# Causal attention: the transposes of the outputs stand two to three scores later in TensorE's order

## The chip, the cores and the metric

The kernel runs on one core of a Trainium2 chip. The metric is the time on the device of one execution, in microseconds; less is better. A core has engines with programs of their own, which meet at semaphores: TensorE (PE, matrix products into the accumulator memory PSUM), VectorE (DVE), ScalarE (ACT), GpSimd (POOL), and SyncE (SP), which issues transfers.

## The reference

A decoder of two layers on x of 2 x 1024 tokens with 256 features: window attention, cross attention and a mixture of experts in the first; causal attention, feed-forward attention to learned slots, cross attention and a mixture of experts in the second. The change touches the causal attention of 16 heads of 16 features:

```python
def causal_sdpa(q, k, v):
    T = q.shape[2]
    d = q.shape[-1]
    scores = jnp.einsum('bhqd,bhkd->bhqk', q, k) / jnp.sqrt(jnp.asarray(d, q.dtype))
    mask = jnp.tril(jnp.ones((T, T), dtype=bool))
    scores = jnp.where(mask, scores, jnp.asarray(-jnp.inf, q.dtype))
    attn = jax.nn.softmax(scores, axis=-1)
    return jnp.einsum('bhqk,bhkd->bhqd', attn, v)
```

## The kernel before

`causal_attention` is one stage of the program. It works off eight quads; a quad is four heads of one batch element (NQ = 8, Q4 = 4). For a quad it does this:

- Pieces. PE computes the scores with the queries on the partitions (L2101, and L2102 adds the causal mask on the diagonal) only to find each row's maximum. DVE reduces them (L2202). There are 22 pieces in a quad: 16 of one head each (tiles 7, 6, 5 and 4 of the queries, pieces 0 to 15), 4 of two heads (16 to 19) and 2 of four heads (20, 21).
- The maxima are split into two bf16 parts, transposed by PE (`turn_maxima`, L2108), copied out by DVE (L2214), and taken by two transfers to the rows under the queries.
- Scores. PE computes the scores again, transposed and less their maximum, keys on the partitions (L2130, L2133 for the mask), 38 per quad, into two PSUM banks (4 and 5) in turn. ACT takes the exponential of each (L2171) into SBUF. Score m waits until the exponential of score m - 2 is read out.
- Mixes. PE multiplies the exponentials with the values, 12 mixes per quad (L2145), four for the first 512 queries (half 0) and eight for the others (half 1), each half into a bank of its own (6 and 7). A column of ones in the values gives the softmax's sum.
- Outputs. When a half's mixes are done, ACT copies its bank to `t_oT` (`copy_o`, L2180); in ACT's order the copy stands behind the exponential of score 14 for half 0, and behind that of score 3 of the next quad for half 1. PE transposes the copy in four pieces (`turn_o`, L2114), and DVE divides by the sum (`outputs`: reciprocal L2221, product L2224) and so stores the result in `v_all`.

Pieces, `turn_maxima` and `turn_o` are the fills. They share two buffers of two PSUM banks each (0 and 1, 2 and 3) in turn, in the order of the list FILLS. `enter` makes a fill wait until the fill two before it was read by DVE:

```python
i = FILLS[kind, q, n]
reach(pe, taken, i - 1)
return 2 * (i % 2)
```

PE's order is a list, ORDER, sorted by a planned time in units of one quad. `when(q, m)` is the time of score m of quad q, from the summed costs that the planner gives ACT's exponentials; mixes stand two scores behind the last score of their group; the pieces are those of a coming quad, spread over the whole unit by DVE's costs. DVE takes the fills in the order of PE's. ACT's order is written out by itself.

Of the kernel before, what the change touches and what calls it, by code (L numbers as in the profile page):

```python
# [1930 lines left out]
def causal_attention(nc, sems, a, ident, ps, scratch, v_all, o_all, spare, wide, hand, tables_in):  # L1931
# [5 lines left out]
    NQ = B * DC * NU  # L1937
# [4 lines left out]
    HT = HALF // P  # L1942
# [3 lines left out]
    NGR = len(GROUPS)  # L1946
# [25 lines left out]
    def mix_after(g):  # L1972

        return LAST[g] + 2

    def when(q, m):
        return q + (score_at[m] if m < NSC else score_at[NSC - 1] + (m - NSC + 1) * 0.02)
    ORDER = [(when(q, m), 0, "score", q, m) for q in range(NQ) for m in range(NSC)]
    ORDER += [(when(q, mix_after(g)) + 1e-6 * (g + 1), 1, "mix", q, g) for q in range(NQ) for g in range(NGR)]
    ORDER += [(q - 1 - LEAD + piece_at[n] - dve_cost[n] / dve_cost.sum(), 2, "piece", q, n) for q in range(NQ) for n in range(len(PIECES))]  # L1980
    ORDER += [(q - LEAD + 0.09, 3, "turn_maxima", q, 0) for q in range(NQ)]
    ORDER += [(when(q, mix_after(NGR * (half + 1) // 2 - 1 if half else HT - 1)) + 0.1, 4, "turn_o", q, half) for q in range(NQ) for half in range(2)]
    ORDER.sort()
    FILLS = {(kind, q, n): i for i, (kind, q, n) in enumerate((kind, q, n) for _, _, kind, q, n in ORDER if kind in ("piece", "turn_maxima", "turn_o"))}
    MIXES = {(q, g): i for i, (q, g) in enumerate((q, n) for _, _, kind, q, n in ORDER if kind == "mix")}
# [887 lines left out]
def decoder(nc, a, out):  # L2873

    sems = Semaphores(nc)
    with ExitStack() as cx:
# [45 lines left out]
        with ExitStack() as hx:  # L2922
            with nc.sbuf_tensor("zeros", [P, XW], F32) as zeros, nc.sbuf_tensor("moments", [P, T, 2], F32) as moments, nc.sbuf_tensor("spread", [P, 3, T], F32) as spread:
# [32 lines left out]
                sems.next_stage()  # L2956
            tables_in = Signal(sems, "slot_tables_in", stages=2)
            causal_attention(nc, sems, a, ident, ps, scratch, v_all, v_all, spare, W[:, 0:EARLY], hand, tables_in)
            sems.next_stage()
        with nc.sbuf_tensor("x1_weights", [P, len(WEIGHTS), DC, D], F32) as weights:  # L2960
# [57 lines left out]
```

## Time and profile before

| | |
|---|---|
| median of 3 runs | 1689.75 us (1689.18 to 1693.12) |
| profiled execution | 1689.78 us, its span 1688.3 us |
| PE busy | 1498.0 us (89%) |
| DVE busy | 846.0 us (50%) |
| ACT busy | 702.4 us (42%) |
| scores L2130, exponentials L2171, maxima L2202, mixes L2145: busy | 114.8, 167.8, 177.5, 81.9 us |
| transposes L2114: 64, busy | 10.0 us |

The profile is of one execution. Times are microseconds from the start of its span. A row of the timeline has start, duration, engine, line, operation, the tiles written and read, the shape, and how many like it follow one another; in brackets stands how long the engine had been idle and what ended the wait. PEld is PE's load of weights. Durations of matmuls reach to the end of the result, so successive ones lie over each other: the distance of starts is what one costs PE. A row of the table of stretches has the stretch, its length, then the busy time of PE, PEld, DVE, ACT and POOL with the number of instructions, the granted clock of PE (1.00 is 2.4 GHz), the share of the DMA engines and GB/s.

### The profile page before, as it was taken

The page shows a single profiled execution, that of the slowest core. Times are in us where ns is not written, and L with a number is a line of the kernel's source. Part 1 is how long each engine was busy: PE and PEld are TensorE (multiplying, and loading weights), DVE is VectorE, ACT ScalarE, POOL GpSimd, SP SyncE. Part 2 cuts the span into 40 slices and gives each one's busy share as a digit, 9 for nine tenths or more (in the row PEclk, how much of TensorE's full clock was granted, in tenths as well). Part 3 has the DMA queues.
Part 4 walks back from the last instruction along what each step waited for, and adds up shares of the span by engine and source line. Part 5 has one row for each costly group of instructions (what it writes and reads, how often), then busy time and mean ns, then how long its engine had stood idle before and what let it go on. Part 6 is the DMA issues. An engine that isn't in the chain of part 4 may idle for free. (4 is left out here: it accounts for less than half of the span.)

```text
span 1688.3 us, 28994 instructions
## 1 busy us (share of the span) xinstructions
PE 1498.0 (89%) x9966; PEld 1147.6 (68%) x9966; DVE 846.0 (50%) x2047; ACT 702.4 (42%) x1129; POOL 500.2 (30%) x517
## 2 busy tenths in 40 slices
PE   7889839999997798999999889997897699999992
PEld 4568729999997574344444266665676599999992
DVE  3768743344342674867677065454356443323232
ACT  2235513444332564266666622221574331444442
POOL 4487553221222124100000021112376242122222
PEclk9899959999999898699999989998999799999996
DMA  9691152222222979122341060000000222233324
GB/s 275 242 335 57 63 203 51 37 38 39 39 36 29 346 224 145 44 39 40 53 63 39 2 274 1 1 0 9 1 2 1 113 77 86 37 48 48 48 47 113
DMA packets 101606, 141.16 MB, mean 84 GB/s; under 512 B 11133, under 2 KB 89419, under 8 KB 99147
## 3 DMA queue, kind: packets, MB, share of 16 engines
q1 hardware_dynamic: 87162, 120.59, 25.3%
q0 software_dynamic: 14304, 18.75, 6.8%
q8 instruction: 82, 1.34, 0.3%
q14 instruction: 58, 0.47, 0.1%
HBM read 73.25 MB, written 66.06 MB: 83 GB/s over the span
## 5 line engine op out<-in xcount | busy, mean ns | idle before, releaser
L2654 PEld LDWEIGHTS ps<-m_rowsT,v_all 128*128 128x128 f32 x2496 | 291.8, 194 | 16.6 <-DVE m_rowsT L2770 10.2
L2654 PE MATMUL ps<-m_rowsT,v_all 128*128 128x128 f32 x2496 | 299.7, 279 | 3.5 <-DVE m_rowsT L2766 3.5
L2664 PE MATMUL ps<-experts_w,m_hid 128*128 (+1 forms) x1064 | 245.4, 379 | 2.1 <-DVE m_out L2803 1.3
L2589 POOL DMA_INDIRECT sums<-m_out,m_rows x78 | 121.1, 1552 | 412.5 <-DVE m_out L2803 220.3
L2171 ACT ACTIVATE experts_w<-ps 128x512 f32<-128x512 f32 (+1 forms) x304 | 167.8, 574 | 134.1 <-PE ps L2133 93.4
L2202 DVE TENSOR_REDUCE t_nm<-ps 128x1 f32<-128x1024 f32 (+7 forms) x176 | 177.5, 1028 | 70.5 <-PE ps L2102 68.8
L2664 PEld LDWEIGHTS ps<-experts_w,m_hid 128*128 128x128 f32 x1064 | 194.8, 190 | 25.4 <-issue 2.9
L2709 ACT ACTIVATE v_all<-experts_w 128x2048 f32 x78 | 148.3, 1903 | 23.2 <-DMA experts_w<-in_w_L 20.3
L2788 DVE TENSOR_TENSOR m_hid<-ps,m_gate 128x512 f32<-128x512 f32 x55 | 38.0, 691 | 190.6 <-ACT m_gate L2718 190.5
L2130 PE MATMUL ps<-experts_w 98*128 98x512 bf16 (+3 forms) x384 | 114.8, 333 | 6.4 <-ACT experts_w L2171 4.3
L2101 PE MATMUL ps<-experts_w 96*128 96x512 bf16 (+3 forms) x384 | 108.6, 362 | 8.7 <-POOLq L2053 4.4
L2715 ACT ACTIVATE m_hid<-m_hid 128x1024 f32<-128x1024 f32 x39 | 41.2, 1057 | 174.4 <-DVE m_hid L2784 174.4
L2718 ACT ACTIVATE m_gate<-ps 128x512 f32<-128x512 f32 x55 | 32.8, 597 | 186.7 <-PE ps L2654 186.6
L2784 DVE TENSOR_TENSOR m_hid<-ps,m_b 128x1024 f32<-128x1024 f32 x39 | 47.8, 1225 | 111.2 <-PE ps L2654 111.2
L839 POOL TENSOR_TENSOR x_att<-x_att,x_top 128x1232 f32<-128x1232 f32 x32 | 73.1, 2285 | 60.7 <-ACT x_att L1226 55.2
L2130 PEld LDWEIGHTS ps<-experts_w 98*128 98x128 bf16 x384 | 36.9, 98 | 71.8 <-ACT experts_w L2171 59.9
L2145 PE MATMUL ps<-experts_w,t_vq 128*32 128x512 f32 (+3 forms) x768 | 81.9, 498 | 0.2 <-ACT experts_w L2171 0.2
L2346 PE MATMUL ps<-experts_w,e_rowsT 128*128 128x512 f32 (+1 forms) x192 | 79.1, 550 | 2.3 <-DVE e_rowsT L2410 1.7
L2374 ACT ACTIVATE e_probs<-ps,e_nmax 128x256 f32<-128x256 f32 (+1 forms) x32 | 25.4, 794 | 125.2 <-DVE e_nmax L2414 125.2
L2362 PE MATMUL ps<-experts_w 128*128 128x256 f32 x320 | 75.5, 383 | 1.1 <-DVE e_y L2425 1.0
L2070 POOL COPY t_vq<-v_all 128x128 f32<-128x128 f32 x32 | 9.4, 293 | 219.1 <-PE ps L2145 215.7
L2101 PEld LDWEIGHTS ps<-experts_w 96*128 96x128 bf16 x384 | 32.7, 102 | 52.1 <-DVE t_nm L2202 33.7
(409 smaller groups left out, 2638.9 us busy)
## 6 DMA issues: line engine op xcount, KB each, us to landing
queue_rows<-zeros SPq DMA_DIRECT2D x16, 2080.0 KB, 19.0
experts_w<-in_w_L SPq DMA_DIRECT2D x8, 2048.0 KB, 14.6
experts_w<-in_w_L SPq DMA_DIRECT2D x9, 1536.0 KB, 14.6
m_rows<-queue_rows SPq DMA_DIRECT2D x78, 130.0 KB, 2.1
experts_w<-q_parts SPq DMA_DIRECT2D x48, 128.0 KB, 4.7
experts_w<-k_parts SPq DMA_DIRECT2D x48, 128.0 KB, 7.5
v_all<-sums SPq DMA_DIRECT2D x8, 512.0 KB, 7.0
q_parts<-d_part_q SPq DMA_DIRECT2D x4, 768.0 KB, 8.0
```

The lines of the kernel that those rows point to most:

```text
L839: pool.tensor_tensor(att[:, m, :, 0:S2], att[:, m, :, 0:S2], top[:, m, :].unsqueeze(2).broadcast_to((P, H, S2)), ALU.subtract).then_inc(lo ...
L2101: last = nc.tensor.matmul(ps[:, at, off:off + hi - lo], qk[0:NR, h, t * P:w], kk[0:NR, h, lo:hi], start=True, stop=hi < w)
L2130: last = nc.tensor.matmul(ps[:, 4 + n % 2, k * w:(k + 1) * w], ks[q % SLOTS][0:NRS, h, t * P:(t + 1) * P], qs[q % SLOTS][0:NRS, h, lo:lo + w],
L2145: last = nc.tensor.matmul(ps[32 * h:32 * h + 32, 6 + half, lo:HALF], vq[q % NU][:, t, h, :], pT[:, (q * NGR + g) % NB, h, lo:HALF], start= ...
L2171: nc.scalar.activation(pT[:, (q * NGR + g) % NB, heads[0]:heads[-1] + 1, lo:HALF], ps[:, 4 + n % 2, 0:len(heads) * (HALF - lo)].rearrange( ...
L2202: nc.vector.tensor_reduce(nm[:, q % 2, heads[0]:heads[-1] + 1, t], src, AX.X, ALU.max, negate=True).then_inc(taken.sem, 1)
L2346: last = nc.tensor.matmul(scores(l, m)[:, lo:lo + w], rowsT[:, m % R, k, :], KEYS[l][:, k, lo:lo + w], start=(k == 0), stop=(k == DC - 1))
L2362: last = nc.tensor.matmul(ps[:, 6, 0:D], pT[:, m % R, c * P:(c + 1) * P], VALUES[l][:, c, :], start=(c == 0), stop=(c == CHUNKS[l] - 1))
L2589: pool.indirect_dma_start(sums, bass.IndirectOffsetOnAxis(ap=rows[:, r % NB, :].bitcast(U32)[:, D:D + 1], axis=0), out[:, (lead + r) % 3, ...
L2654: last = nc.tensor.matmul(ps[:, 2 + 2 * m + c // 4, (c % 4) * P:(c % 4 + 1) * P], entering, row, start=(k == 0), stop=(k == DC - 1))
L2664: last = nc.tensor.matmul(ps[:, 1, 0:D], hid[:, n % 2, c * P:(c + 1) * P], leaving, start=(c == 0), stop=(c == FC - 1))
L2709: nc.scalar.activation(enterw[:, r % 2, :], W[:, bass.ds(e * WE, IN)], ACT.Copy).then_inc(weights_ready.sem, 1)
```

## The change

The planned time of `turn_o` gets 0.17 of a quad's unit added in place of 0.1. Nothing else is edited.

```diff
-    ORDER += [(when(q, mix_after(NGR * (half + 1) // 2 - 1 if half else HT - 1)) + 0.1, 4, "turn_o", q, half) for q in range(NQ) for half in range(2)]
+    ORDER += [(when(q, mix_after(NGR * (half + 1) // 2 - 1 if half else HT - 1)) + 0.17, 4, "turn_o", q, half) for q in range(NQ) for half in range(2)]
```

PE's order at the first of two places, the transposes of half 1 of the former quad; the first two rows are score 4. Before:

```order
L2130 MATMUL ps<-experts_w 128x384
L2133 MATMUL ps<-t_causalT,t_identb 128x128
L2114 MATMUL ps<-ident,t_oT 128x128 x4
L2101 MATMUL ps<-experts_w 128x512
L2101 MATMUL ps<-experts_w 128x256
L2102 MATMUL ps<-t_causal,t_identb 128x128
L2130 MATMUL ps<-experts_w 128x384
L2133 MATMUL ps<-t_causalT,t_identb 128x128
L2145 MATMUL ps<-experts_w,t_vq1 32x512 x4
```

And now, from score 5 on (score 4 and piece 9 stand ahead of it as one sees them before, without the transposes between):

```order
L2130 MATMUL ps<-experts_w 128x384
L2133 MATMUL ps<-t_causalT,t_identb 128x128
L2145 MATMUL ps<-experts_w,t_vq1 32x512 x4
L2130 MATMUL ps<-experts_w 128x384
L2133 MATMUL ps<-t_causalT,t_identb 128x128
L2101 MATMUL ps<-experts_w 128x512
L2101 MATMUL ps<-experts_w 128x256
L2102 MATMUL ps<-t_causal,t_identb 128x128
L2130 MATMUL ps<-experts_w 128x384
L2133 MATMUL ps<-t_causalT,t_identb 128x128
L2114 MATMUL ps<-ident,t_oT 128x128 x4
L2130 MATMUL ps<-experts_w 128x256
```

The transposes (L2114) stood between score 4 and piece 9. Now piece 9, score 5, mix 0, score 6, piece 10 and score 7 stand ahead of them, and score 8 and piece 11 behind.

PE's order at the second place, the transposes of half 0 of the same quad; the first rows are the end of piece 16. Before:

```order
L2101 MATMUL ps<-experts_w 128x512
L2102 MATMUL ps<-t_causal,t_identb 128x128
L2114 MATMUL ps<-ident,t_oT 128x128 x4
L2130 MATMUL ps<-experts_w 128x512
L2145 MATMUL ps<-experts_w,t_vq0 32x512 x4
L2130 MATMUL ps<-experts_w 128x512
L2101 MATMUL ps<-experts_w 128x512
L2102 MATMUL ps<-t_causal,t_identb 128x128
L2101 MATMUL ps<-experts_w 128x512
L2102 MATMUL ps<-t_causal,t_identb 128x128
L2130 MATMUL ps<-experts_w 128x512 x2
```

And now, from score 16, which follows piece 16 directly:

```order
L2130 MATMUL ps<-experts_w 128x512
L2145 MATMUL ps<-experts_w,t_vq0 32x512 x4
L2130 MATMUL ps<-experts_w 128x512
L2101 MATMUL ps<-experts_w 128x512
L2102 MATMUL ps<-t_causal,t_identb 128x128
L2101 MATMUL ps<-experts_w 128x512
L2102 MATMUL ps<-t_causal,t_identb 128x128
L2130 MATMUL ps<-experts_w 128x512
L2114 MATMUL ps<-ident,t_oT 128x128 x4
L2130 MATMUL ps<-experts_w 128x512
L2101 MATMUL ps<-experts_w 128x384
```

The transposes stood between piece 16 and score 16. Now score 16, mix 4, score 17, piece 17 and score 18 stand ahead of them, and score 19 and piece 18 behind.

DVE's order changes with the fills. One piece of the difference, of one quad's unit (L2202 are the maxima of pieces, L2221 and L2224 the outputs):

```order
-L2202 TENSOR_REDUCE t_nm<-ps 128x1 x7
+L2202 TENSOR_REDUCE t_nm<-ps 128x1 x9
 L2221 RECIPROCAL t_inv<-ps 128x16
 L2224 TENSOR_TENSOR v_all<-ps,t_inv 128x4x64
-L2202 TENSOR_REDUCE t_nm<-ps 128x1 x7
-L2202 TENSOR_REDUCE t_nm<-ps 128x2
+L2202 TENSOR_REDUCE t_nm<-ps 128x1 x5
+L2202 TENSOR_REDUCE t_nm<-ps 128x2 x2
 L2221 RECIPROCAL t_inv<-ps 128x16
 L2224 TENSOR_TENSOR v_all<-ps,t_inv 128x4x64
-L2202 TENSOR_REDUCE t_nm<-ps 128x2 x3
+L2202 TENSOR_REDUCE t_nm<-ps 128x2 x2
```

The first outputs come two pieces of one head later, the second ones one piece of two heads later. Fifteen of the sixteen `turn_o` are moved in this way; that of the last quad's half 1 stays the last entry of the list.

## Rows read from the trace of the kernel before

**Rows 1.** Busy time, clock and transfers by stretch; the second is one quad's period.

```profile
700.00:706.00 6.00, 5.95 (x23) 2.77 (x22) 4.63 (x5) 2.47 (x5) 0.00 (x0) 0.50 0.00 0
...
770.51:804.68 34.17, 32.91 (x270) 14.43 (x266) 23.89 (x30) 21.90 (x40) 1.18 (x4) 1.00 0.34 48
```

**Rows 2.** Line of the transposes: what ended PE's idle time before them.

```profile
  DVE t_nm L2202: 10.0, 13
...
  ACT t_oT L2180: 8.7, 16
```

**Rows 3.** Timeline of ACT and DVE, first place.

```profile
772.17 1.96 DVE L2202 TENSOR_REDUCE t_nm<-ps 128x1 f32<-128x896 f32 x2 [1.03 <-PE ps L2102]
...
772.45 1.26 ACT L2171 ACTIVATE experts_w<-ps 128x512 f32<-128x512 f32 x2
...
773.60 0.59 ACT L2180 ACTIVATE t_oT<-ps 128x512 f32<-128x512 f32 x1
...
775.85 0.96 DVE L2202 TENSOR_REDUCE t_nm<-ps 128x1 f32<-128x768 f32 x1
...
777.32 2.05 DVE L2202 TENSOR_REDUCE t_nm<-ps 128x1 f32<-128x768 f32 x2 [0.51 <-PE ps L2102]
```

**Rows 4.** Timeline of PE, first place.

```profile
773.10 0.34 PE L2130 MATMUL ps<-experts_w 98*128 98x384 bf16 x1
...
774.34 0.63 PE L2114 MATMUL ps<-ident,t_oT 128*128 128x128 f32 x4 [0.84 <-ACT t_oT L2180]
...
774.80 0.49 PE L2101 MATMUL ps<-experts_w 96*128 96x512 bf16 x2
...
775.19 0.33 PE L2130 MATMUL ps<-experts_w 98*128 98x384 bf16 x1
...
776.73 0.49 PE L2101 MATMUL ps<-experts_w 96*128 96x512 bf16 x2
...
777.83 0.49 PE L2101 MATMUL ps<-experts_w 96*128 96x512 bf16 x2
```

**Rows 5.** Timeline of PE, second place.

```profile
783.76 0.38 PE L2101 MATMUL ps<-experts_w 96*128 96x512 bf16 x1
...
784.67 0.63 PE L2114 MATMUL ps<-ident,t_oT 128*128 128x128 f32 x4 [0.19 <-ACT t_oT L2180]
...
785.13 0.38 PE L2130 MATMUL ps<-experts_w 98*128 98x512 bf16 x1
...
786.67 0.38 PE L2101 MATMUL ps<-experts_w 96*128 96x512 bf16 x1
...
787.22 0.69 PE L2130 MATMUL ps<-experts_w 98*128 98x512 bf16 x2
...
787.74 0.33 PE L2101 MATMUL ps<-experts_w 96*128 96x384 bf16 x1
```

**Rows 6.** Timeline of ACT and DVE, second place.

```profile
782.88 1.15 ACT L2171 ACTIVATE experts_w<-ps 128x512 f32<-128x512 f32 x2 [0.41 <-PE ps L2130]
...
784.52 1.23 DVE L2202 TENSOR_REDUCE t_nm<-ps 128x2 f32<-128x1024 f32 x1 [0.29 <-PE ps L2102]
...
785.55 0.60 ACT L2171 ACTIVATE experts_w<-ps 128x512 f32<-128x512 f32 x1 [0.54 <-PE ps L2130]
...
787.42 2.09 DVE L2202 TENSOR_REDUCE t_nm<-ps 128x2 f32<-128x1024 f32 x2 [1.01 <-PE ps L2102]
```

**Rows 7.** Timeline of ACT and PE, both places of the last period.

```profile
941.07 1.73 ACT L2171 ACTIVATE experts_w<-ps 128x512 f32<-128x512 f32 x3
...
943.90 0.33 PE L2130 MATMUL ps<-experts_w 98*128 98x384 bf16 x1
...
948.53 2.84 ACT L2171 ACTIVATE experts_w<-ps 128x512 f32<-128x512 f32 x5 [0.65 <-PE ps L2133]
...
952.47 0.38 PE L2130 MATMUL ps<-experts_w 98*128 98x512 bf16 x1
...
954.86 0.88 PE L2130 MATMUL ps<-experts_w 98*128 98x512 bf16 x2 [0.47 <-ACT experts_w L2171]
```

## The prediction

> **What bounds the stage.** The change touches one stage, causal attention, from 701 to 972 us, so I went to its trace by stage, then by line, then instruction by instruction. I call the 34 us in which one quad's scores are worked off a period, and number scores 0 to 37, mixes 0 to 11 and pieces 0 to 21 as the code does; in a period the pieces are those of the next quad.
>
> The table by period [rows 1] shows TensorE (PE) busy for 32.91 of 34.17 us with the clock at 1.00 (2.4 GHz), VectorE (DVE) 23.89 and ScalarE (ACT) 21.90. PE's own order therefore sets the pace, and time is lost where PE stands. The view of the transposes' line [rows 2] gives two releasers of the idle time before the 64 transposes: DVE's maxima with 10.0 us in 13 cases, ACT's copy of the outputs with 8.7 us in 16. These lie over each other (one is the weight load's idle time, the other the matmul's). In the one period that I read, the maxima had long been read and the copy was what ended last. Both places of a transpose show it:
>
> First place (half 1 of the former quad, behind score 4). ACT ran the exponentials of scores 2 and 3 until 772.45 + 1.26 = 773.71, then the copy until 773.60 + 0.59 = 774.19 [rows 3]. The transposes started at 774.34 after 0.84 us of idle PE [rows 4]. Score 5 behind them needs only the exponentials of score 3, ready since 773.71, but started at 775.19.
>
> Second place (half 0 of the same quad, behind piece 16). The transposes started at 784.67 after 0.19 us of idle time, score 16 at 785.13 [rows 5]; its exponentials of score 14 were ready at 782.88 + 1.15 = 784.03 [rows 6].
>
> **What the change does, step by step.** Fifteen of sixteen transposes move (the last of all stays last): seven at the first place (periods 1 to 7), eight at the second (periods 0 to 7). No instruction is added. The four transposes cost PE 0.46 us, from their start to that of score 16 [rows 5], wherever they stand. DVE's reciprocal and multiplication move with them, behind piece 10 and behind piece 17. ACT's, GpSimd's and the DMA queues' orders stay. What changes is what PE waits for:
>
> *a. The wait for the copy goes.* At its new place three scores have passed since the copy, so it is done.
>
> First place: piece 9 may start when the maxima of piece 7 are read, the first of the two reductions that fill 772.17 to 774.13 [rows 3], so at about 773.3; it takes 774.80 to 775.19 = 0.39 us [rows 4], and score 5 can follow at 773.71 + 0.06 = 773.77. (The 0.06 us from a finished producer to PE is my choice: score 4 started at 773.10 [rows 4], 0.05 us behind the exponentials of score 2, which end at 772.45 + 0.60 = 773.05 with the duration of that shape [rows 3, 6]; the transposes stood 0.15 us behind the copy, 774.34 - 774.19.) Score 5 thus comes 775.19 - 773.77 = 1.42 us sooner. Mix 0, score 6 and piece 10 keep their distances behind it, so piece 10 starts at 776.73 - 1.42 = 775.31.
>
> Second place: piece 16 needs 0.55 us of PE, read from piece 17, which has the same shape (786.67 to 787.22) [rows 5]. Score 16 starts at 783.76 + 0.55 = 784.31 instead of 785.13, and piece 17 equally 0.82 us sooner, at 785.85.
>
> *b. A wait for DVE comes.* The pieces, the transposes of the maxima and those of the outputs share two PSUM buffers in turn: fill i waits until fill i-2 is read. Before, the piece behind the transposes had them and the piece ahead of them as neighbours, and PE passed the old wait while it stood for the copy. Now piece 11 is two fills behind piece 10, and piece 18 two behind piece 17.
>
> First place: the maxima of piece 10 started 777.32 - 776.73 = 0.59 us behind it [rows 3, 4] and take 0.96 us, the row of the same shape at 775.85 [rows 3]. Unshifted, piece 11 could start at 777.32 + 0.96 + 0.06 = 778.34, 0.51 us behind its old start of 777.83. With the shift of 1.42 that is 776.92, 0.91 us sooner. PE itself would be there earlier: 777.83 - 776.73 + 0.46 = 1.56 us behind piece 10, at 776.87.
>
> Second place: the maxima of piece 17 started at 787.42 and take 1.23 us, as those of piece 16 [rows 6]; unshifted, piece 18 could start at 787.42 + 1.23 + 0.06 = 788.71, 0.97 us behind 787.74 [rows 5]. With the shift of 0.82 it is 0.15 us late. PE would be ready at 785.85 + 1.07 + 0.46 = 787.38, so it stands for half a microsecond before piece 18; scores 20 and on, and mix 5, are queued behind it, and ACT waits for them. The following fill (piece 19 behind the transposes) needs only DVE's two short operations, long done.
>
> *c. Nothing else moves.* From piece 12 on (and from piece 19) each instruction stands in the old order with the old neighbours, so a shift is carried on whole. The quads' loads and the lowered maxima were no releaser of PE in these rows.
>
> *d. The last period has no pieces*, so b is missing. Exponentials of score 3 end at 941.07 + 1.73 = 942.80, score 5 can start at 942.86 instead of 943.90: 1.04 us. Exponentials of score 14 end at 948.53 + 2.84 = 951.37, score 16 can start at 951.43 instead of 952.47: 1.04 us. The transposes then stand before scores 8 and 19, where PE idles for ACT anyway (0.47 us before score 19 [rows 7]), which hides their 0.46.
>
> Sum: 6 x (0.51 - 1.42) = -5.46; 7 x (0.97 - 0.82) = +1.05; last period -2.08. Together -6.5 us. The profiled execution took 1689.78 us (1688.3 of it span), the median of the runs is 1689.75, so the same sum holds for both: **1683.2 us**, 0.39% less. A measurement of this kernel can tell about 0.3% (5.1 us) from no change, so the forecast is only 1.5 us beyond that bound.
>
> Bounds of the unknown costs. With a lag of 0.15 us in place of 0.06 the terms are 6 x (0.60 - 1.33) + 7 x (1.06 - 0.82) - 1.90 = -4.6 (1685.2); with none, 6 x (0.45 - 1.48) + 7 x (0.91 - 0.82) - 2.20 = -7.8 (1682.0). I keep 0.06, since the waits in question are of score 4's kind. If b did not bind at all, the second place would gain 787.74 - 787.38 = 0.36 in place of losing 0.15, seven times: 1679.7. If a saved nothing, it is the rival of the other sign below.
>
> **A rule that speaks against it.** The clock stood at 1.00 in each whole period although PE waited 0.84 us at one point of it [rows 1, 4]; the new wait before piece 18 is shorter than that one. The Trainium skill, TensorE: Matmul & The Clock Gate, section "A second HAM failure mode: psum-queue depth-cycling", tells of a kernel whose PE idled briefly between groups of matmuls while it went through its PSUM banks, and whose clock fell and rose again and again. By that rule the stage would be slower; the trace here does not agree, since the same pattern with a longer wait kept its clock.
>
> **The rivals.**
>
> *Only part is kept, no change to be told.* The shifts a1 = 1.42 and a2 = 0.82 rest on the next thing not being late. The total is 6(0.51 - a1) + 7(0.97 - a2) - 2.08. If the maxima of piece 17 are delayed, say because DVE still has the outputs or an earlier piece, a2 falls; at 0.4 the total is -3.6 (1686.2), at 0 it is -0.8 (1689.0). For it: DVE is busy 70% of a period. Against: DVE had been idle 1.01 us before those maxima. A second way to the same result is the clock elsewhere: the stage runs at 1.2 GHz at its start (23 matmuls in 6 us, against 270 in 34.17, or 47 in 6, at full clock [rows 1]), so 4 us more at 1.2 GHz anywhere cost 2 us and hide the margin. The three runs of before lie 3.9 us apart. Chance 0.28, 1684.7 to 1692.
>
> *The saved wait was not the real one, and the new one is: slower.* If score 5 and score 16 did not come sooner (ACT, not the copy's place, being what holds them), a1 = a2 = 0 and the reading two fills back stays: +0.51 six times, +0.97 seven times, nothing in the last period: +9.9, 1699.7 us. The waits of b cost 6 x 0.51 + 7 x 0.97 = 9.9 us, the shifts give 6 x 1.42 + 7 x 0.82 + 2.08 = 16.3; so the sign turns where less than three fifths of the shifts is had. For it: ACT is the releaser before score 19 too [rows 7]. Against: ACT's rows end at 773.71 and 784.03, well before the old starts. Chance 0.04.
>
> *The clock falls at the new waits.* At 1.2 GHz PE does half as much in a microsecond [rows 1]. Three microseconds of it in each of eight periods would cost 12 us: 1695. Chance 0.02, since the longer wait of before did not do it.
>
> *The wait of b is milder:* 1679.7 as worked out above. Chance 0.04.
>
> **Numbers.** The forecast itself has 0.62, with its own range 1681 to 1684.7. The range of 8 in 10 goes from 1680.0, near the case without b, to 1687.2, which takes in most of the partial case. Faster by over 0.3%: 0.62 + 0.04 = 0.66. Within: 0.28. Slower: 0.06.
>
> **What the profile after should show.** A full period of 33.4 us (34.17 - 0.91 + 0.15), and the last 2.1 us shorter. No idle PE before the transposes with ACT's copy as releaser; instead about 0.05 us before piece 11 and 0.5 us before piece 18, released by DVE's maxima. Score 5 starts 3.3 us behind score 0 instead of 4.7. If score 5 comes sooner but the period is not shorter, look before piece 11 and piece 18: step b was too small. If the wait before piece 18 is missing, b was too large. If the stage is 6.5 us shorter and the whole is not, the clock of another stage took it.

## The result, and the profile after

Six runs of the changed kernel took 1680.63 us (median; 1678.14 to 1682.39), six of the kernel before 1688.6. The ratio is 0.9948 (95% interval 0.9936 to 0.996). Two repetitions with more runs of the kernel before gave 0.9936 (0.9917 to 0.9956) and 0.9962 (0.9943 to 0.9982). The kernel is faster. 1683.2 us was forecast: the measured time lies 0.4 us below the forecast's own range (1681 to 1684.7) and inside the range of 8 in 10 (1680.0 to 1687.2). The forecast ratio (0.9961) lies just outside the first interval, outside the second and inside the last. Both places moved by three scores (5 to 7 and 16 to 18), where the title says two to three.

The table of stretches of the kernel after has the first six microseconds of the stage, period 0, a full period and the last one to the transposes' last start; the second row of [rows 1] answers to the third here.

```profile
700.00:706.00 6.00, 5.92 (x31) 2.61 (x32) 5.09 (x6) 2.93 (x6) 0.00 (x0) 0.68 0.00 0
701.33:735.25 33.92, 32.98 (x255) 14.42 (x254) 24.02 (x29) 21.35 (x39) 0.00 (x0) 0.96 0.01 2
768.57:801.88 33.31, 32.59 (x270) 14.39 (x266) 23.80 (x30) 21.80 (x40) 1.17 (x4) 1.00 0.34 50
933.63:962.35 28.72, 24.72 (x196) 8.28 (x193) 1.36 (x4) 21.58 (x42) 0.00 (x0) 1.00 0.00 1
```

The same stretches of the kernel before:

```profile
701.28:736.34 35.06, 34.40 (x255) 15.03 (x253) 24.01 (x29) 21.34 (x39) 0.00 (x0) 0.92 0.01 2
939.86:970.64 30.78, 24.82 (x196) 8.15 (x193) 1.37 (x4) 21.79 (x42) 0.00 (x0) 1.00 0.00 1
```

A full period fell from 34.17 to 33.31 us, the last by 2.06 us. Period 0 fell by 1.14 us with a clock of 0.96 in place of 0.92: in this execution PE came to 2.4 GHz sooner, in instructions that the change doesn't touch (the clock is 1.00 from 708 us on in both profiles, the first transposes come at 716).

The first place, timeline of PE, then of ACT, of PE's weight loads and of DVE, kernel after (answers to [rows 3, 4]):

```profile
771.15 0.34 PE L2130 MATMUL ps<-experts_w 98*128 98x384 bf16 x1
...
771.39 0.49 PE L2101 MATMUL ps<-experts_w 96*128 96x512 bf16 x2
...
771.82 0.34 PE L2130 MATMUL ps<-experts_w 98*128 98x384 bf16 x1
...
773.37 0.49 PE L2101 MATMUL ps<-experts_w 96*128 96x512 bf16 x2
...
773.98 0.61 PE L2114 MATMUL ps<-ident,t_oT 128*128 128x128 f32 x4
...
774.97 0.50 PE L2101 MATMUL ps<-experts_w 96*128 96x512 bf16 x2
```

```profile
770.50 1.26 ACT L2171 ACTIVATE experts_w<-ps 128x512 f32<-128x512 f32 x2
```

```profile
774.97 0.11 PEld L2101 LDWEIGHTS ps<-experts_w 96*128 96x128 bf16 x2 [0.27 <-DVE t_nm L2202]
```

```profile
773.96 0.96 DVE L2202 TENSOR_REDUCE t_nm<-ps 128x1 f32<-128x768 f32 x1 [0.91 <-PE ps L2102]
```

Score 5 starts 0.67 us behind score 4 (771.15), where it was 2.09 (773.10 to 775.19 in [rows 4]): 1.42 us sooner, as worked out. It now starts 0.06 us after the exponentials of scores 2 and 3 end at 770.50 + 1.26 = 771.76. Piece 11 starts at 774.97, 0.05 us after the maxima of piece 10 were read at 773.96 + 0.96 = 774.92. Measured from score 4 it comes 3.82 us behind instead of 4.73: 0.91 us sooner.

The second place, timeline of PE and then of DVE, kernel after (answers to [rows 5, 6]). The last row of PE is score 20.

```profile
780.92 0.38 PE L2101 MATMUL ps<-experts_w 96*128 96x512 bf16 x1
...
781.47 0.38 PE L2130 MATMUL ps<-experts_w 98*128 98x512 bf16 x1
...
783.01 0.38 PE L2101 MATMUL ps<-experts_w 96*128 96x512 bf16 x1
...
783.78 0.60 PE L2114 MATMUL ps<-ident,t_oT 128*128 128x128 f32 x4
784.22 0.38 PE L2130 MATMUL ps<-experts_w 98*128 98x512 bf16 x1
785.04 0.34 PE L2101 MATMUL ps<-experts_w 96*128 96x384 bf16 x1 [0.44 <-DVE t_nm L2202]
...
785.50 0.38 PE L2130 MATMUL ps<-experts_w 98*128 98x512 bf16 x1
```

```profile
783.76 1.23 DVE L2202 TENSOR_REDUCE t_nm<-ps 128x2 f32<-128x1024 f32 x1 [0.86 <-PE ps L2102]
```

Score 16 follows piece 16 after 0.55 us (781.47 - 780.92), where it was 1.37. Piece 18 waits for the maxima of piece 17, read at 784.99, and starts 4.12 us behind piece 16, where it was 3.98. That is the loss of 0.15. Score 20 then comes 0.46 us behind piece 18. In the kernel before it came 0.55 behind (788.29 - 787.74), since it waited for ACT; the row of PE's weight loads there shows that wait:

```profile
788.28 0.10 PEld L2130 LDWEIGHTS ps<-experts_w 98*128 98x128 bf16 x1 [0.22 <-ACT experts_w L2171]
```

The view of the transposes' line of the kernel after (answers to [rows 2]) has one wait left, that of the last transposes, which don't move (the first row is their weight load, the second their matmul):

```profile
  issue: 1.0, 1
  ACT t_oT L2180: 0.8, 1
```

### The profile page after: what moved, and what is told of

It reads as the page before. It is cut to its first block and busy times, and to the rows that moved or that the text cites. A ratio compares the mean times of both kernels' runs of the same rounds, so it can differ in the third digit from the quotient of the medians.

```text
span 1681.0 us, 28994 instructions
## 1 busy us (share of the span) xinstructions
PE 1496.0 (89%) x9966; PEld 1148.4 (68%) x9966; DVE 846.4 (50%) x2047; ACT 701.6 (42%) x1129; POOL 500.2 (30%) x517
## 5 line engine op out<-in xcount | busy, mean ns | idle before, releaser
L2202 DVE TENSOR_REDUCE t_nm<-ps 128x1 f32<-128x1024 f32 (+7 forms) x176 | 177.5, 1029 | 69.9 <-PE ps L2102 68.3
```

The lines of the kernel that those rows point to most:

```text
L2202: nc.vector.tensor_reduce(nm[:, q % 2, heads[0]:heads[-1] + 1, t], src, AX.X, ALU.max, negate=True).then_inc(taken.sem, 1)
```

## The experiments

Theory A: the effect is the sum of waits inside the stage, the copy's wait taken away and a wait for the fill two before put in its place. Theory B: something else adds to it. Theories C and D, on the comparison itself and on the other stages, come up at `same`. Each experiment shows its stretch of one full period, from the first exponential of the third quad to that of the fourth, by the table of stretches; with the kernel before that stretch is 34.17 us, with the changed one 33.31.

**again and again2: the changed kernel, unedited.**

> The changed kernel once more, unedited. In its first profile the attention stage from the first score to the last transposes took 961.02 - ... = 8.3 us less than before, of which the full periods give 0.853 us each, six times, the last period 2.07 us, and period 0 gives 1.14 us, where TensorE's clock rose 3.1 us sooner than before. Theory A (the waits): periods 1 to 6 are shorter by 0.85 us each and the last by 2.07 again; period 0 by the order alone is about even; the stage gains 7.2 us, and the kernel about 7.2 us (ratio 0.9957). Theory B (something outside the waits adds to it): the median gains 8.8 us or more again (ratio 0.9948).

> The changed kernel a third time, in one call with the kernel before compared to itself. Theory A: periods of 33.31 us, the stage 7.1 us shorter, and the time beyond that follows the time at 1.2 GHz: at the same total of it, 7 us faster than before. Theory B: more than 8.8 us at the same total.

Ratios 0.9936 (0.9917 to 0.9956) and 0.9962 (0.9943 to 0.9982). By the median `again` gained 9.1 us, which meets the mark of theory B (8.8 or more), while its stage gained the 7.1 that follow from theory A; `again2` gained 6.5 us at the same time at 1.2 GHz as the kernel before (187.5 and 187.8 us, worked out as below), which fits theory A. So the waits make the gain of the stage, and something outside them added to the whole in `again`; the part on the clock below takes this up. First the period of `again`, then period 0 and the stage from the first exponential to the end of the last transposes:

```profile
772.65:805.95 33.30, 32.58 (x273) 14.40 (x265) 23.78 (x30) 21.79 (x40) 1.18 (x4) 1.00 0.35 50
704.41:739.33 34.92, 34.00 (x261) 14.93 (x259) 23.86 (x28) 21.35 (x39) 0.00 (x0) 0.93 0.01 2
704.41:966.51 262.10, 251.47 (x2016) 107.91 (x2014) 160.28 (x199) 173.13 (x320) 7.09 (x24) 0.99 0.25 38
```

And the stage of the kernel before:

```profile
702.06:736.89 34.83, 34.16 (x261) 14.89 (x259) 23.78 (x28) 21.34 (x40) 0.00 (x0) 0.93 0.01 2
702.06:971.27 269.21, 253.65 (x2016) 107.91 (x2014) 160.77 (x199) 173.96 (x320) 7.04 (x24) 0.99 0.24 37
```

With the clock at 0.93 in period 0 in both, the stage is 7.11 us shorter; period 0 itself is longer by 0.09 us. (Period 0 is no sharp measure: in two other profiles with the old order of PE it took 34.79 and 34.41 us, also with 0.93.) In the first profile of the kernel after the stage took 260.87 us and in `again2` 261.09, both with 0.97 in period 0. The expectation of `again` begins with a difference left unfinished; its terms are the ones that count.

**first_only: only half 1 moves.**

```diff
-    ORDER += [(when(q, mix_after(NGR * (half + 1) // 2 - 1 if half else HT - 1)) + 0.1, 4, "turn_o", q, half) for q in range(NQ) for half in range(2)]
+    ORDER += [(when(q, mix_after(NGR * (half + 1) // 2 - 1 if half else HT - 1)) + (0.17 if half else 0.1), 4, "turn_o", q, half) for q in range(NQ) for half in range(2)]
```

> Only the transposes of half 1 move (0.17); those of half 0 stay at 0.1. Theory A (the two places are independent, the first gives the gain): a full period takes 34.17 - 0.90 = 33.27 us, slightly less than with both moved (33.31), the last period is 1.04 us shorter, the kernel 6.4 us faster (ratio 0.9962). Rival (both places share the gain about evenly, as 16 transposes each lose a wait for the copy): a full period of about 33.7 us and 4 us in all.

```profile
768.71:801.98 33.27, 32.81 (x273) 14.36 (x265) 23.70 (x30) 21.79 (x41) 1.18 (x4) 1.00 0.33 50
```

A period of 33.27 us, as theory A has it: the first place alone gives all of the gain of a full period, and the rival (33.7) falls. The stage is 6.5 us shorter (262.71), near the 6.4 expected. The kernel gained more: ratio 0.9937 (0.992 to 0.9954) where 0.9962 was expected.

**second_only: only half 0 moves.**

```diff
-    ORDER += [(when(q, mix_after(NGR * (half + 1) // 2 - 1 if half else HT - 1)) + 0.1, 4, "turn_o", q, half) for q in range(NQ) for half in range(2)]
+    ORDER += [(when(q, mix_after(NGR * (half + 1) // 2 - 1 if half else HT - 1)) + (0.1 if half else 0.17), 4, "turn_o", q, half) for q in range(NQ) for half in range(2)]
```

> Only the transposes of half 0 move (0.17); those of half 1 stay at 0.1. Theory A (the wait of piece 18 for the maxima of piece 17 takes the 0.82 us back and 0.15 more; 0.10 of it returns at score 20): a full period takes 34.17 + 0.05 = 34.22 us, the last period is 1.04 us shorter, the kernel within 1 us of before. Rival (the copy's wait is simply gone): a full period is 0.36 us shorter, the kernel 3.5 us faster.

```profile
769.73:803.94 34.21, 32.69 (x273) 14.46 (x265) 23.98 (x30) 21.91 (x40) 1.19 (x4) 1.00 0.34 48
```

34.21 us: no gain in a full period, 0.04 lost. The rival (33.81) falls. The stage is only 0.68 us shorter (268.53), but the kernel was not within 1 us of before, as expected; it came out at 0.996 (0.9943 to 0.9977). More on that below.

**second_mix: half 0 behind mix 4.** The planned time 0.11 moves only the transposes of half 0, two scores less far.

```diff
-    ORDER += [(when(q, mix_after(NGR * (half + 1) // 2 - 1 if half else HT - 1)) + 0.1, 4, "turn_o", q, half) for q in range(NQ) for half in range(2)]
+    ORDER += [(when(q, mix_after(NGR * (half + 1) // 2 - 1 if half else HT - 1)) + 0.11, 4, "turn_o", q, half) for q in range(NQ) for half in range(2)]
```

> Planned time 0.11: the first place stays as before (behind score 4), only the transposes of half 0 move, behind mix 4. Theory A (a transposing fill two behind a long maxima, as the neighbours of before have it, brings no wait; the gain is the wait for the copy): a full period of 34.17 - 0.35 = 33.82 us, the last period 0.58 us shorter, the stage 3.0 us. That is 0.39 us per period better than second_only, whose transposes stand two scores later (34.21). Rival (the later the better at this place): a full period of 34.2 us or more.

```profile
771.83:805.66 33.83, 32.76 (x273) 14.50 (x265) 24.00 (x30) 21.78 (x40) 1.18 (x4) 1.00 0.34 49
```

33.83 us against 34.21 with the later place, and the rival (34.2 or more) falls. With the transposes behind mix 4 the fill two before piece 18 is the transposes, which DVE reads early; with the later place it is piece 17, whose maxima take 1.23 us. PE shows no idle time before piece 18 in `second_mix`; so the later place costs 0.38 us more. Ratio 0.9963 (0.9947 to 0.998).

**behind_mix and behind_mix2: both places behind a mix (0.13).**

```diff
-    ORDER += [(when(q, mix_after(NGR * (half + 1) // 2 - 1 if half else HT - 1)) + 0.1, 4, "turn_o", q, half) for q in range(NQ) for half in range(2)]
+    ORDER += [(when(q, mix_after(NGR * (half + 1) // 2 - 1 if half else HT - 1)) + 0.13, 4, "turn_o", q, half) for q in range(NQ) for half in range(2)]
```

> Both transposes at 0.13, which puts them behind mix 0 and behind mix 4: two scores instead of three to four pass, and the piece behind the transposes again has them and the piece ahead as neighbours in the two buffers. Theory A (the fill two back sets the loss): no wait before piece 18, score 19 and on come 0.35 us sooner than before; piece 11 at the first place 0.95 us sooner; a full period of 34.17 - 1.30 = 32.87 us. The last period gains about 1.15 us. Kernel 9.3 us faster than before (ratio 0.9945). Rival (the farther behind the copy, the better): worse than the changed kernel, a full period above 33.31 us.

> The kernel with both transposes at 0.13 a second time. Theory A (the stage is the effect): full periods of 32.90 us as in its first profile, the stage 8.9 to 10.1 us shorter by whether TensorE's clock rises early in period 0, the kernel about 9 us faster (ratio 0.9945), with a time beyond that only as far as the time at 1.2 GHz is less. Theory D (something beyond the stage that the variants do away with for good): 0.992 or lower again at the same time at 1.2 GHz.

```profile
767.02:799.92 32.90, 32.67 (x273) 14.47 (x265) 23.80 (x30) 21.68 (x41) 1.18 (x4) 1.00 0.33 50
```

32.90 us, 0.41 less than the changed kernel, in both; the rival (above 33.31) falls, and in its stage (259.12 and 259.11 us) this is the best of all versions tried. The ratios were 0.9913 (0.9889 to 0.9938), beyond the 0.9945 expected, and 0.9946 (0.9932 to 0.9961). The stage is the same in both, so it isn't what parts them; the time at 1.2 GHz, worked out as below, was 175.3 us in the first and 187.2 in the second.

**read_more_after and read_more_before: one more reduction ahead of the maxima of piece 17.** Its value is overwritten by the one that follows.

```diff
+                if n == 17:
+                    nc.vector.tensor_reduce(nm[:, q % 2, heads[0]:heads[0] + 1, t], src[:, 0:1, :], AX.X, ALU.max)
+                    dve.drain()
                 nc.vector.tensor_reduce(nm[:, q % 2, heads[0]:heads[-1] + 1, t], src, AX.X, ALU.max, negate=True).then_inc(taken.sem, 1)
```

> The changed kernel, with one more reduction by VectorE (128x512, one head of piece 17) ahead of the maxima of piece 17; its value is overwritten. Theory A (piece 18 waits for the maxima of piece 17, two fills back, and nothing hides them): the period grows by the whole of the addition, 0.6 to 0.7 us, to about 33.95 us. Rival (piece 18 waits for something else): the period stays at 33.31.

> The kernel before, with the same additional reduction ahead of the maxima of piece 17. Theory A (there the fill behind piece 17 is piece 18, which needs only the transposes ahead, and piece 19 comes 1.8 us later): the period stays at 34.17 us within 0.1. Rival (VectorE's total work sets the period): it grows by 0.6 us here too.

The period with the addition in the changed kernel, then PE's row of piece 18 there:

```profile
771.00:805.08 34.08, 32.59 (x273) 14.39 (x265) 24.49 (x31) 21.80 (x41) 1.17 (x4) 1.00 0.36 49
```

```profile
787.70 0.34 PE L2101 MATMUL ps<-experts_w 96*128 96x384 bf16 x1 [1.21 <-DVE t_nm L2205]
```

And in the kernel before:

```profile
772.93:807.09 34.16, 32.90 (x273) 14.42 (x265) 24.57 (x31) 21.89 (x40) 1.17 (x4) 1.00 0.31 48
```

Each ran once. DVE is busy some 0.7 us more in both. The changed kernel's period grows by 0.77 us, the whole of the addition (the maxima of piece 17 start 0.76 us behind the added reduction; 0.6 to 0.7 had been expected), and the wait before piece 18 grows from 0.44 to 1.21; the kernel before doesn't notice (34.16). The wait that the change put in is this one, and DVE's total work is not what counts.

**copy_early: the copy moves instead of the transposes.**

```diff
-                    if q and m == 3:
+                    if q and m == 2:
                         copy_o(q - 1, 1)
-                    if m == mix_after(HT - 1) + 2:
+                    if m == mix_after(HT - 1) + 1:
                         copy_o(q, 0)
```

> The transposes stay where they were before (0.1); instead ScalarE makes both copies one exponential sooner, behind score 13 and behind score 2 of the next quad. Theory A (the lateness of the copy is what PE stood for): at the first place score 5 comes about 0.59 us sooner, at the second score 16 0.36 us; a full period of 34.17 - 0.95 = 33.2 us, kernel some 7 us faster than before, with no new wait for VectorE since the order of the fills is the old one. Rival (the place of the transposes in PE's order itself is what counts, for instance because they part piece 9 from score 4): a full period of 34.1 us or more.

```profile
766.42:799.62 33.20, 32.78 (x273) 14.38 (x265) 23.90 (x30) 21.72 (x41) 1.17 (x4) 1.00 0.34 50
```

33.20 us, as expected, and the rival (34.1) falls: with the transposes where they were, the gain comes too. Timeline of PE, scores 4 and 5 and then piece 16 and score 16:

```profile
768.47 0.34 PE L2130 MATMUL ps<-experts_w 98*128 98x384 bf16 x1
...
769.95 0.33 PE L2130 MATMUL ps<-experts_w 98*128 98x384 bf16 x1
...
778.52 0.38 PE L2101 MATMUL ps<-experts_w 96*128 96x512 bf16 x1
...
779.53 0.38 PE L2130 MATMUL ps<-experts_w 98*128 98x512 bf16 x1
```

Score 5 comes 1.48 us behind score 4 instead of 2.09, score 16 1.01 behind piece 16 instead of 1.37: 0.61 and 0.36 us, together the 0.97 of the period. The stage is 7.3 us shorter (261.93). Ratio 0.9929 (0.9906 to 0.9952).

**copy_early_mix: both, 0.13 and the earlier copy.**

> Copies one exponential sooner and the transposes at 0.13, behind mixes 0 and 4. Theory A: the copy is no longer waited for at 0.13 already, so its being earlier gives nothing more: a full period as with 0.13 alone, 32.87 us, within 0.1. Rival (each later exponential waits for the copy, and scores for it): another 0.2 us or more per period, either way.

```profile
770.45:803.87 33.42, 32.95 (x273) 14.46 (x265) 23.79 (x30) 21.71 (x40) 1.17 (x4) 1.00 0.32 50
```

Here I was wrong: 33.42 us, 0.52 more than with 0.13 alone, and the rival had it. Score 5 in this kernel, timeline of PE, and before it ACT's:

```profile
772.33 0.59 ACT L2180 ACTIVATE t_oT<-ps 128x512 f32<-128x512 f32 x1
772.81 1.58 ACT L2171 ACTIVATE experts_w<-ps 128x512 f32<-128x512 f32 x3
```

```profile
773.47 0.34 PE L2130 MATMUL ps<-experts_w 98*128 98x384 bf16 x1 [0.20 <-ACT experts_w L2171]
```

The copy now stands ahead of the exponential of score 3, for which score 5 waits, and pushes it back. With the transposes out of the way this exponential is what PE is waiting for. Score 5 comes 0.98 us behind score 4 (772.49) where it is 0.66 in `behind_mix`, and score 16 0.75 behind piece 16 where it is 0.56: 0.32 and 0.19 us, together the 0.5 of the period. Ratio 0.9962 (0.9948 to 0.9977).

This is also the only profile in which the clock fell in the last period, which took 32.07 us against 29.77 in `behind_mix`:

```profile
938.88 0.34 PE L2130 MATMUL ps<-experts_w 98*128 98x384 bf16 x1 [0.59 <-ACT experts_w L2171]
```

```profile
940.00:944.00 4.00, 3.79 (x28) 1.85 (x23) 0.68 (x2) 1.14 (x3) 0.00 (x0) 0.66 0.00 0
```

PE had waited 0.23 us and then 0.59 us for ACT shortly before. The kernel before waited 0.83 us at the same place of its last period and kept 1.00, so the cause isn't shown.

**same: the kernel before compared with itself.**

> The kernel before, unedited, taken as the one to be compared. All variants so far came out 2 to 6 us further below the kernel before than their attention stage is shorter; second_only most of all (stage 0.7 us shorter, kernel 6.8 us faster). Theory A (the stage is the whole effect, the rest is how much time TensorE happens to spend at 1.2 GHz in other stages, which differs from batch to batch): this run may come out a few us off as well, and its profile has the full periods of 34.17 us. Theory C (the comparison itself favours whatever is compared): its ratio is 0.997 or lower. Theory D (the kernel before is slowed in other stages by something that the variants do away with): its ratio is 1.000 within 0.001 and its time at 1.2 GHz that of before, 189 us.

Ratio 0.9999 (0.9987 to 1.0012). Theory C falls; the comparison favours nobody. The mark of theory D was met, with 1.000 and 189.0 us at 1.2 GHz; that of theory A (a few us off) was not. `behind_mix2`, made to part them, came out at 0.9946 and not at D's 0.992. Neither theory is shown.

## Why the prediction was right or wrong

*a, the waits for the copy.* Right to the hundredth: score 5 came 1.42 us sooner, score 16 0.82 (1.37 - 0.55). `copy_early` shows that the copy was the cause, `first_only` that a full period's gain comes from the first place. The lag of 0.06 us, which the prediction had chosen from one pair of rows, is the one that these waits showed: 0.06, 0.05 and 0.05 us before score 5, piece 11 and piece 18.

*b, the wait for the fill two before.* Right: piece 11 comes 0.91 us sooner, piece 18 0.14 later (4.12 - 3.98), and `read_more_after` with its counterpart shows the cause. The idle time before piece 18 reads 0.44 us, half a microsecond was forecast. Before piece 11 PE stood longer than the 0.05 us forecast: its weight load was idle for 0.27 us. The forecast had added the transposes' 0.46 us to an old distance that held a wait of score 8 (777.48, 0.20 behind the mask of score 7), and the two now lie over each other. The sum isn't touched, since the maxima set the start of piece 11.

*c, "nothing else moves".* This is the step of the sum that failed. Score 20 had waited for ACT in the kernel before; behind the later piece 18 it waits no longer, which gives back 0.09 us in every period with pieces. The shift at the second place is 0.05 us, not 0.15; `second_only` shows it alone (34.21). Periods 1 to 6 gained 0.85 us each instead of 0.76, period 0 lost 0.09 (`again`) instead of 0.15: 0.6 us in all.

*d, the last period.* Right: 2.06 us measured against 2.08.

So the stage gained 7.1 us where 6.5 was forecast. The rest of what was measured lies outside the stage, in a term that the sum had put at nothing: the clock elsewhere. The time that a run spends at 1.2 GHz is worked out as its span x (1 - granted clock) x 2. Over 67 runs of the kernel before, on four chips, it was 188.7 us in the mean, at 1691.3 us; over the 19 runs of the changed kernel 184.2 us, at 1682.2 us. I reckon half of this time as lost, an estimate; over the 67 runs the whole time rose by 0.56 us for each microsecond of it. Half of the 4.5 us between the two kernels is 2.3 us, and 9.1 - 2.3 = 6.8 us is left, near the stage's 7.1. Taken batch by batch it leaves 5.6 us (`again`) and 6.0 (`again2`), so this accounting is good to about a microsecond. At `second_only` (12 runs: 174.2 us at 1.2 GHz, 1684.2 us) it leaves 7.1 - 7.3 = nothing, and its stage is 0.7 us shorter. One of the places where the clock differs is the cross attention, 180 us behind the end of the stage. The table of stretches there, of the kernel before and of `second_only`:

```profile
1151.27:1196.27 45.00, 35.48 (x185) 23.35 (x184) 21.47 (x51) 8.80 (x15) 10.28 (x20) 0.85 0.04 9
```

```profile
1149.13:1194.13 45.00, 32.91 (x187) 21.91 (x187) 22.36 (x48) 11.28 (x21) 13.82 (x21) 0.96 0.05 9
```

Such a stretch is not the same in every profile of one kernel: the changed kernel had 0.85, 0.96 and 0.85 there in its three, the kernel before 0.89 in its second. And the time at 1.2 GHz differs ahead of the stage too, where no edit reaches: from 5 us to the start of the stage it is 107.9 us in the first profile of the kernel before, 107.3, 107.7 and 103.6 in the three of the changed one, and 100.9 in `second_only`, summed over stretches of 5 us.

The prediction had the clock elsewhere only as something that hides the gain; it added to it instead, by some 2 us as estimated. That part of the measured time is luck as far as the prediction goes. In all nine comparisons of a kernel with another order that have several runs and the clock of both, the time at 1.2 GHz was below that of the kernel before in the same batch, by 0.2 to 14.3 us; compared with itself the kernel before had 189.0 us, 1.2 more. That speaks against mere chance, but `behind_mix2`, `copy_early_mix` and `again2` lay within 2 us of it (187.2, 188.9 and 187.5). The cause stays open.

*The rivals.* Of the slower one, the waits for VectorE were real and cost what was said, but the shifts were had in full, so it did not decide. The partial one and the milder wait fall with the same rows; the second way to the partial one, more time at 1.2 GHz elsewhere, went the other way. The clock did not fall at the new waits: 1.00 in each full period, with 0.44 us of idle time before piece 18. The Trainium skill, TensorE: Matmul & The Clock Gate, section "A second HAM failure mode: psum-queue depth-cycling", tells of a clock that falls and rises again while PE idles briefly between groups of matmuls. The full periods of this stage don't show it, before or after: 1.00 with 0.84 and 0.44 us of idle PE.

## What to carry to other kernels

When a step moves in an in-order queue, price it as two numbers read from the trace: how much sooner the steps behind its old place can start, and when the buffer that the step behind its new place needs is read. Where two buffers are used in turn the new neighbours decide. A fill waits for the reading of the fill two before it: here a wait came up when that was a piece whose maxima take 1.23 us, and none when it was the transposes. And look whether another wait stands nearby, since it takes or gives back a part. Of two cures for one wait (moving the waiter, moving the work waited for) both together were worse by 0.5 us per period than the better one alone.

## What the runs showed of the hardware

The length of one full period repeats within 0.02 us from profile to profile (33.30 to 33.32 in three profiles of the changed kernel, 34.16 and 34.17 in two of the one before), so the effect of an edit within a stage can be read from one profile, while the whole kernel's time wanders by several microseconds with the time at 1.2 GHz in other stages (1685.5 to 1699.5 us over 67 runs of the kernel before). PE took up a matmul 0.05 to 0.06 us after the exponentials or maxima it waited for, and the transposes 0.15 us after the copy (774.19 to 774.34 [rows 3, 4]). The ratios of three comparisons of the same kernel were 0.9948, 0.9936 and 0.9962.
